# Attention scores on four PSUM banks and probabilities on two, in place of three and three

### What does this kernel compute?

```python
h = layernorm(x)
q, k, v = (h @ W for W in (Wq, Wk, Wv))              # (8, 512, 16 heads, 8)
s = einsum('bqhd,bkhd->bhqk', q * 8 ** -0.5, k)
p = softmax(where(causal, s, -inf))
x = x + einsum('bhqk,bkhd->bqhd', p, v).reshape(8, 512, 128) @ Wo + bo
h = layernorm(x)                                      # 4096 tokens
top_p, top_i = top_k(softmax(h @ gate_w.T), 2)
y = relu(h @ w1[e] + b1[e]) @ w2[e] + b2[e]           # for each expert e, (128 -> 512 -> 128)
out = x + sum over the two chosen experts of top_p * y
```

### What was edited?

The eight banks are shared out anew: psS has four, psT two. Within a step, score tasks 0 to 3 instead of 0 to 2 are issued ahead of the weighted sums, and the probability tasks, of which some stood in pairs, now each have a score task ahead of them as far as there are enough. The bank of psT that is gone is replaced by the fourth of psS where the first batches and the mixture of experts used it.

```diff
-RING = 3
+SRING, PRING = 4, 2
...
 def score_turn(s, a):
-    return (s * NSCORE + a) % RING, (s * NSCORE + a) // RING
+    return (s * NSCORE + a) % SRING, (s * NSCORE + a) // SRING
 def prob_turn(s, n):
-    return (s * NPROB + n) % RING, (s * NPROB + n) // RING
+    return (s * NPROB + n) % PRING, (s * NPROB + n) // PRING
...
-        psS = ps("psS", [P, RING, 512])
-        psT = ps("psT", [P, RING, 512])
+        psS = ps("psS", [P, SRING, 512])
+        psT = ps("psT", [P, PRING, 512])
...
-        banks = [psT[:, 0, :], psT[:, 1, :], psT[:, 2, :], psS[:, 2, :]]
+        banks = [psT[:, 0, :], psT[:, 1, :], psS[:, 3, :], psS[:, 2, :]]
...
-                sc(0, 1)
+                sc(0)
                 if before:
                     probs(s, b, g, 0)
+                sc(1)
+                if before:
                     probs(s, b, g, 1)
-                sc(2)
+                sc(2, 3)
...
                 weighed(*KEY_BLOCKS)
                 if nxt:
                     turn_shift(s + 1, b + (g + 1) // GROUPS, (g + 1) % GROUPS)
-                sc(3)
+                sc(4)
                 if before:
                     probs(s, b, g, 2)
-                sc(4, 5)
+                sc(5)
                 probs(s, b, g, 3)
...
                 sc(6)
                 probs(s, b, g, 4)
+                sc(7)
                 probs(s, b, g, 5)
-                sc(7)
+                sc(8)
                 probs(s, b, g, 6)
-                sc(8)
...
                 sc(9)
                 probs(s, b, g, 7)
...
+                sc(10)
                 probs(s, b, g, 8)
-                sc(10)
                 probs(s, b, g, 9)
```

More of the change, by code:

```diff
@@ L82, in late_batch, with on_ring_of @@
     return int(b >= KNOWN)
-def on_ring_of(tasks, bank):
-    return len(range(bank, tasks, RING))
+def on_ring_of(tasks, bank, ring):
+    return len(range(bank, tasks, ring))
 def on_ring(n, end):
     return len(range(n, end, Y_RING))
-RING = 3
+SRING, PRING = 4, 2
 SCORE_TASKS = (
@@ L278, in layer @@
         late = psS[:, 1, :]
-        banks = [psT[:, 0, :], psT[:, 1, :], psT[:, 2, :], psS[:, 2, :]]
+        banks = [psT[:, 0, :], psT[:, 1, :], psS[:, 3, :], psS[:, 2, :]]
         xT_bank, q_bank, k_bank, v_bank = (
-            (psO[:, :], psT[:, 2, :]), (psT[:, 0, :], psO[:, :]), (psT[:, 1, :], psS[:, 2, :]), (psM[:, :], psS[:, 1, :]))
+            (psO[:, :], psS[:, 3, :]), (psT[:, 0, :], psO[:, :]), (psT[:, 1, :], psS[:, 2, :]), (psM[:, :], psS[:, 1, :]))
         x_in, w_in, wo_in, gate_in = sems("x_in", BATCH), sem("w_in"), sem("wo_in"), sem("gate_in")
@@ L298, in layer @@
         v_loaded = sem("v_loaded")
-        scores_ready, scores_used = sems("scores_ready", RING), sems("scores_used", RING)
+        scores_ready, scores_used = sems("scores_ready", SRING), sems("scores_used", SRING)
         shift_step, shift_split = sem("shift_step"), sems("shift_split", 2)
         shiftT_ready, shiftT_copied = sem("shiftT_ready"), sem("shiftT_copied")
-        prob_ready, prob_done, masked = sems("prob_ready", RING), sems("prob_done", RING), sem("masked")
+        prob_ready, prob_done, masked = sems("prob_ready", PRING), sems("prob_done", PRING), sem("masked")
         pv_first, pv_done = sem("pv_first"), sem("pv_done")
@@ L1186, in _ @@
                 weigh(STEPS - 1, GROUPS - 1, i)
-            for bank in range(RING):
-                pe.wait_ge(scores_used[bank], on_ring_of(STEPS * NSCORE, bank))
-                pe.wait_ge(prob_done[bank], on_ring_of(STEPS * NPROB, bank))
+            for bank in range(SRING):
+                pe.wait_ge(scores_used[bank], on_ring_of(STEPS * NSCORE, bank, SRING))
+            for bank in range(PRING):
+                pe.wait_ge(prob_done[bank], on_ring_of(STEPS * NPROB, bank, PRING))
             expert_of = expert_reader(pe)
```

### What does the profiler show before the change?

One profiled execution on the slowest core, in us unless ns is written; L12 is line 12 of the kernel. 1 busy time (PEld: TensorE's weight loads), 2 busy tenths in 40 slices (PEclk: granted clock), 3 DMA queues, 4 the chain that ended last, 5 costly groups with the idle time before them and its releaser, 6 DMA issues.

```text
span 526.9 us, 14330 instructions
## 1 busy us (share of the span) xinstructions
PE 468.9 (89%) x4121; PEld 330.4 (63%) x4121; DVE 416.6 (79%) x1519; ACT 358.0 (68%) x782; POOL 286.2 (54%) x579
## 2 busy tenths in 40 slices
PE   3898999999999999999999999989787789999981
PEld 1644646656545555555565556459677689998971
DVE  6888888998998999899898898875656555557865
ACT  7476777767767876876877858875546457776750
POOL 5513454454666766666667665725555555545532
PEclk9859999999999999999999999999999899999997
DMA  7324233133233233233233325812122222225553
GB/s 226 127 85 132 70 101 105 52 105 100 71 110 114 73 102 115 79 100 111 85 99 117 92 81 172 232 46 64 52 71 78 82 67 74 70 83 176 178 171 101
DMA packets 49453, 54.92 MB, mean 104 GB/s; under 512 B 6563, under 2 KB 41553, under 8 KB 49376
## 3 DMA queue, kind: packets, MB, share of 16 engines
q1 hardware_dynamic: 44736, 45.18, 29.6%
q0 software_dynamic: 4320, 8.47, 4.8%
q10 hardware_dynamic: 320, 0.36, 0.2%
HBM read 34.96 MB, written 17.90 MB: 100 GB/s over the span
## 4 chain that ended last, share of the span: by engine, by line
PE 54%; DVE 26%; ACT 6%; issue 6%; another core or an unknown queue 4%; DMA 3%; POOL 1%; ACTq 1%; POOLq 0%; SPq 0%; DVEq 0%
PE psO L1046 11%; DVE psS L1360 9%; PE psS L1009 8%; PE psT L1208 7%; DVE maxs L1363 6%; PE psM L1219 5%; PE psO L1219 5%; PE psT L1022 4%; PE psS L1208 2%; ACT PT L822 2%; PE psS L1198 2%; PE psS L1012 1%; DVE xn L1289 1%; DVE maxs L1360 1%
## 5 line engine op out<-in xcount | busy, mean ns | idle before, releaser
L822 ACT ACTIVATE PT<-psT 128x512 f32<-128x512 f32 x320 | 172.4, 597 | 70.7 <-PE psO L1046 45.8
L1360 DVE CUSTOM_DVE_ANT_0 psS<-mask_row,psS 128x512 f32<-128x512 bf16 (+1 forms) x232 | 142.8, 624 | 27.5 <-PE psS L1009 27.3
L1009 PE MATMUL psS<-Ks,Qs 96*128 96x128 bf16 (+3 forms) x512 | 134.2, 310 | 11.4 <-DVE maxs L1363 6.4
L598 POOL TENSOR_SCALAR_AFFINE_SELECT PT<-PT 128x512 f32<-128x512 f32 x124 | 76.7, 633 | 70.2 <-ACT PT L822 68.4
L706 POOL DMA_INDIRECT token_y<-Qs,y_row x71 | 70.9, 998 | 75.9 <-DVE Qs L1761 41.8
L1022 PE MATMUL psT<-Qs,Ks 108*128 108x384 bf16 (+3 forms) x512 | 109.0, 299 | 2.8 <-ACT PT L822 2.1
L1009 PEld LDWEIGHTS psS<-Ks,Qs 96*128 96x128 bf16 x512 | 50.6, 99 | 56.3 <-DVE maxs L1363 25.4
L629 POOL DMA_INDIRECT sorted_x<-xn,place x64 | 63.2, 987 | 30.8 <-issue 11.3
L1363 DVE TENSOR_REDUCE maxs<-psS 128x2 f32<-128x512 f32 (+3 forms) x120 | 76.2, 671 | 3.3 <-PE psS L1012 2.6
L1046 PE MATMUL psO<-PT,Vs 128*32 128x512 f32 (+3 forms) x1024 | 75.8, 436 | 0.5 <-ACT PT L822 0.5
L1022 PEld LDWEIGHTS psT<-Qs,Ks 108*128 108x128 bf16 x512 | 44.0, 97 | 30.0 <-ACT PT L822 9.9
(11 more groups left out here) (260 smaller groups left out, 749.8 us busy)
## 6 DMA issues: line engine op xcount, KB each, us to landing
Qs<-q_parts SPq DMA_DIRECT2D x96, 96.0 KB
Ks<-k_parts SPq DMA_DIRECT2D x95, 96.0 KB
xs_t<-sorted_x SPq DMA_DIRECT2D x71, 65.0 KB
w_sb<-in_L_ffn_w SPq DMA_DIRECT2D x16, 256.0 KB
k_parts<-kparts SPq DMA_DIRECT2D x8, 384.0 KB, 3.2
q_parts<-qparts SPq DMA_DIRECT2D x8, 384.0 KB, 3.4
x_all<-in_L_attn_x SPq DMA_DIRECT2D x8, 256.0 KB, 4.9
v_all<-token_y SPq DMA_DIRECT2D x4, 512.0 KB
```

Source lines behind the costliest of these rows:

```text
L598: pool.affine_select(out=square, in_=square, compare_op=ALU.is_ge, fill=0.0, base=0, pattern=[[0, GH], [1, P]], channel_multiplier=-1).the ...
L822: act.activation(PT[:, n * T:(n + 1) * T], psT[:, bank, :], ACT.Exp).then_inc(prob_done[bank], 1)
L1009: last = pe.matmul(psS[:, bank, c0:c0 + n], Qs[0:QK_ROWS, g, h, j * P:n], Ks[0:QK_ROWS, g, h, 0:n], start=True, stop=alone)
L1360: dve.tensor_tensor_reduce(src, mask_row[:, (CH - 1 - j) * P:], src, 1.0, NEG, ALU.add, ALU.max, maxs[:, par, j, h:h + 1]).then_inc(scores ...
```

### How long did it take before?

| | before |
|---|---|
| time, median of 3 (lowest to highest) | 509.28 us (507.67 to 510.44) |
| span of the profiled execution | 526.9 us |
| PE busy | 468.9 us, 89% |
| VectorE (DVE) busy | 416.6 us, 79% |
| ScalarE (ACT) busy | 358.0 us, 68% |
| GpSimd (POOL) busy | 286.2 us, 54% |
| exponentials, L822 (320) | 172.4 us, 597 ns each |
| maxima with the mask, L1360 (232) | 142.8 us, 624 ns each |
| weighted sums, L1046 (1024) | 75.8 us busy |
| mean granted TensorE clock | 0.974 |

### Did it help?

Run time went up by 1.8%.

The changed kernel takes 517.74 us (median of 4, 516.03 to 518.92) against 508.48 us (median of 4, 506.38 to 510.44; the time before in the section ahead is that of the first three of these): ratio 1.0176, 95% interval 1.0137 to 1.0214. It is slower by about 9 us.

The account below looks back on a forecast made before the run. TensorE and VectorE were taken to bound the attention in turns. About 11 us gained from TensorE's waits less some 5 us lost to ScalarE gave 6 us at best, taken as about 5: 504.5 us, range 497 to 513 us.

Parts of the forecast that it names:

- What bounds the attention: In the attention, steps of about 10 us: no engine full, TensorE (47.37 of 50 us) and VectorE (46.05) bounding in turns.
- VectorE no longer holds TensorE up: At the step's end, TensorE stops waiting for VectorE to free a score bank: gain at most 0.41 us a step, about 11 us.
- the price of the missing bank: At the two banks of probabilities, TensorE waits for ScalarE: 0.15 to 0.2 us a step lost, some 5 us.
- the longer wait for the sums: ScalarE's 1.46 us wait a step for the weighted sums grows by up to 0.5 us, mostly held by 2.6 us idle.
- the place that the prediction had named: Probability task 1, ahead of the sums, now needs the exponentials of task 9 of the step before, where it needed task 8's.
- The strongest way to the other side: Rival: ScalarE's round, from task 9's exponentials to task 0's, becomes the bound, adding 0.25 us a step: 516 us; slower 0.24.
- The busy share of TensorE: In the attention, TensorE was read as busy for 47.37 of 50 us, its work not shrinking with the change.

### Why the prediction of a faster kernel was wrong

**The main cause.** The kernel became 9 us slower (508.48 to 517.74 us) because the attention has two PSUM banks for probabilities in place of three, and TensorE, which fills them, waits until ScalarE has emptied one by taking the exponentials. With that bank alone taken away and left unused, and all else in the order of before, the kernel took 523.42 against 507.09 us, 16.3 us more, and TensorE's weight loads waited 33.4 us for ScalarE in 20 steps, where they had waited 5.7. The new order of TensorE's tasks brought back some 6 us of this, to 517.74 us. The bank given to the scores brought nothing: in the order of before, 523.65 us with it and 523.42 us without it. With ScalarE's exponentials cut to half their columns in both kernels, the loss was gone: the changed one took 501.16 and the one before 502.93 us. So the loss comes from ScalarE's pace at the two banks. With two banks the new order doesn't add to it; with three for each ring it cost 7 us (514.87 against 507.7 us), since the fourth score task then waited for VectorE ahead of the sums.

**What bounds the attention: half right.** The prediction had TensorE and VectorE take turns as the bound, with VectorE idle 0.87 us a step during the weighted sums and TensorE waiting for VectorE at the end of a step. The chain of work that ended last agrees for the kernel before: the masked maxima hold 19.1% of it between 100 and 300 us, and the exponentials aren't among its twelve largest lines. But ScalarE stood close behind: with half of the exponentials' columns left out, the kernel before took 502.93 against 507.09 us, 4.2 us less. When a bank was taken from it, the chain turned: the maxima 8.9%, the exponentials 10.6%.

**VectorE no longer holds TensorE up: right, and worth nothing.** TensorE's weight loads for scores waited 20.1 us for VectorE in 20 steps before and 0.9 us after. The prediction booked up to 0.41 us a step as gain, some 11 us, from the waits of the matmuls alone (4.9 + 3.4 us in 20 steps). The weight loads waited more, and nearly all of it went, but the time went to another wait at the same engine, that for ScalarE, and in the order of before the fourth score bank was worth nothing (523.65 us with it, 523.42 us without), where 11 us had been booked. Putting the fourth score task back behind the sums left the time as it was, 516.9 us, so even the new lead of VectorE didn't count while ScalarE set the pace.

**The step that failed: the price of the missing bank.** The prediction took 0.15 to 0.2 us a step, some 5 us in all, as lost by TensorE waiting for ScalarE, since ScalarE's 2.6 us of idle time a step would mostly hold the longer wait for the sums. That wait grew as it allowed, by 0.4 us a step (29.3 to 37.6 us in 20 steps, where it had up to 0.5), but TensorE's weight loads waited 5.7 us for ScalarE in 20 steps before and 33.6 us after, 1.4 us more a step. The price by the clock is the 16.3 us of the run without the bank, three times the estimate. The idle time could not be used because of where it lies: of ScalarE's 53.3 us of idle time in these 20 steps of the changed kernel, 37.6 stand at the weighted sums, when TensorE fills no bank and ScalarE can work only on what was filled ahead. With three banks the exponentials of the last task could be left over for the sums; with two they must be done before the second probability task, which stands ahead of the sums. In one step of the changed kernel TensorE waits 0.89 us for that, and ScalarE then stands 2.00 us. This is the place that the prediction had named, but only part of the loss: it holds 7.4 of the 33.6 us. The rest stands at the other probability tasks, each of which now needs the exponentials of the task two before it, where it was three, and outside of the sums ScalarE has little to spare. In the step that gives it copies and normalisations besides, the time from sums to sums grew from 9.79 to 10.75 us.

**The strongest way to the other side, named but priced as the less likely.** ScalarE's round (the last exponentials, the second probability task, the sums, the first exponentials of the next set) was named as the bound, with 516 us, near the 517.74 us measured; slower by over 0.5% got a chance of 0.24. That its 0.25 us a step is what the attention lost (7.8 us in 31 steps) is luck: it is what remains of 16.3 us lost by the bank and some 6 us won back by the order, and the prediction had neither. The round was also closed at the wrong place. The prediction let it run through the first block of the sums, which releases the first exponentials. With these released from that wait, the kernel still took 517.27 us, and ScalarE stood 40.8 us in 20 steps at the next instruction, the copy of the finished sums. So the first block holds nothing up; that the round closes at the end of the sums fits this, but was not tried by itself.

**The busy share of TensorE misled.** It was read as nearly full: 47.37 of 50 us, and 47.47 after. Between 100 and 300 us TensorE was busy for 189.7 us with 1777 matmuls before, for 188.3 us with 1750 after, and for 188.2 us with 1711 where the bank alone was taken away: less work in nearly the same busy time. Its matmuls overlap in the profile when they stand closely, and cover more time when they are held apart. The probability matmuls, the same 512 of about 300 ns each, cover 109.0 us before and 123.5 us after. That is due to the waits and to the new order both: 115.6 us with the bank alone taken away, 119.2 us in the new order with three banks of them. The weight loads, busy for 112.7 us of those 200 us before, 106.2 us after and 105.9 us with the bank alone taken away, show that less was done. The Trainium skill says of this, in Perfetto Trace Analysis, section Identifying the Most-Contended Engine, that matmul busy time is not a good measure of how close TensorE is to its limit (the roofline), because pipelined matmuls look smaller in the trace, and that the busy share of the weight loads is one of two measures to use instead. These traces agree on both points, but not on the direction: here the busy time did not look small, it stayed high while less was done. The same page advises, in its section Matmuls, to let independent groups of matmuls rotate through PSUM banks so that emptying one overlaps the matmuls of the next; the run with one bank fewer puts a price on it here, 16.3 us.

**What stays open.** With two banks of probabilities the new order took about 6 us less than the old. That its single probability tasks do it is inferred: the order's other part, the fourth score task ahead of the sums, made no difference (516.9 us with it behind them), and the single tasks were not tried by themselves. TensorE's waits for ScalarE do not show these 6 us: they are 33.6 us in 20 steps in the new order and 33.4 us in the old with the bank alone taken away. So the sum of these waits shows where the time goes, not how much of it.

### What carries over to other kernels?

Idle time of an engine counts as slack only where it has input ready: look in which phase it lies, and count the banks filled when that phase begins. A ring between a producer that pauses (here 2.36 us of sums a step) and a consumer that also has other work can need its depth for that pause, and a bank moved to the busier consumer can just move the wait. Before moving one, take it from the ring that gives without handing it to the other, and run that.

### What did the runs show of the hardware that was not expected?

In the profiles, exponentials on ScalarE overlap when the next is ready: one over 512 columns takes 0.60 us alone, and two in a row take 1.09 us together, 0.10 us less than twice the mean of 0.594 us. Over half the columns one takes 380 ns in place of 594, so by an estimate from these two lengths, with the rest taken as proportional to the columns, about 0.17 us doesn't depend on them (2 x 380 - 594 = 166 ns). The cut saved 0.21 us each where 0.25 us had been expected.
